# A two-layer graph attention kernel: edges in 105 slices without overlap in place of 108 with overlap, and one-hots several tiles at a time

## The diff under test

The list is cut into 105 slices of 1920 entries that do not overlap. A node whose edges straddle a boundary belongs to the slice where it ends. Its running maximum goes on in `carF`, whose first column is now the last of the slice before. Its sums go on in five steps: ScalarE copies `p_acc` to `kept_acc`; TensorE picks the straddling row out of it (`p_carry`); VectorE scales it by the exponential of the difference of the maxima (a 16th column of `alpha`, `peak` and `logit`); and TensorE adds it to the next `p_acc` before the last tile. VectorE reads `kept_acc` in place of `p_acc`. The one-hots of several tiles are one comparison of two broadcast tensors. The packing works on two parts a row in place of four, with shifts of up to 63 places in place of 31, one round of three operations more.

```diff
-SUB = 4
-ROOM = 404
-SHIFT_BITS = 5
+SUB = 2
+ROOM = 806
+SHIFT_BITS = 6
-LIST_AT = 12
+LIST_AT = 13
...
-    NC = -(-M // (CAP - HEAD))
+    NC = -(-M // CAP)
...
 # TensorE, agg_block
                         if not (isinstance(b, int) and b < 2):
-                            pe.wait_ge(s["acc_read"], b - 1)
+                            pe.wait_ge(s["kept_ok"], b - 1)
                         for t in range(T):
...
+                            if t == 2 and not (isinstance(b, int) and b == 0):
+                                pe.wait_ge(s["kept_ok"], b)
+                                pe.matmul(p_carry, pick[1 - q][:, 1:2], kept_acc[:, 0:HW], start=True, stop=True).then_inc(s["brought"], 1)
+                            if t == T - 1 and not (isinstance(b, int) and b == 0):
+                                pe.wait_ge(s["carry_in"], b)
+                                pe.matmul(p_acc[q][:, 0:HW], ident[0:1, :], carry_row[:], start=False, stop=False)
...
-                    ch.steps(NC, 3, 3, agg_block, unroll=6)
+                    ch.steps(NC, 3, 6, agg_block, unroll=6)
 # ScalarE, normed
-                        nc.scalar.copy(owned[q][:], chunk_base[:, 1, bass.ds(b, 1)])
 # ScalarE, first in agg_block for slice b - 1
+                    def keep(b, q, s=s):
+                        act.wait_ge(s["main_done"], b + 1)
+                        if not (isinstance(b, int) and b == 0):
+                            act.wait_ge(s["acc_read"], b)
+                        pick_rows(b, q)
+                        nc.scalar.copy(kept_acc[:], p_acc[q][:, 0:GW]).then_inc(s["kept_ok"], 1)
 # VectorE
                     def onehots(q, t0, t1, s=s):
-                        for t in range(t0, t1):
-                            m = vec.tensor_scalar(onehot_b[q][:, t, :], node_iota_b[:, :], dloc[:, t:t + 1], None, ALU.is_equal)
+                        wide = [P, t1 - t0, P]
+                        m = vec.tensor_tensor(onehot_b[q][:, t0:t1, :], node_iota_b[:].unsqueeze(1).to_broadcast(wide), dloc_b[:, t0:t1].unsqueeze(2).to_broadcast(wide), ALU.is_equal)
...
                     def own_step(i, b, q, r, s=s):
-                        acc = p_acc[q]
+                        acc = kept_acc
                         if i == 0:
-                            dve.wait_ge(s["main_done"], b + 1)
+                            dve.wait_ge(s["kept_ok"], b + 1)
...
+                        if later:
+                            c_before = ch.do(vec.tensor_copy(carF[:, 0:1], carF[:, P:P + 1]))
                         dve.wait_ge(s["rows_done"], b + 1)
...
-                        vec.tensor_tensor_scan(carF[:, 1:P + 1], row_pen[:, 0, :], rows[:, 0, :], -BIG, ALU.add, ALU.max)
+                        vec.tensor_tensor_scan(carF[:, 1:P + 1], row_pen[:, 0, :], rows[:, 0, :], carF[:, 0:1], ALU.add, ALU.max)
...
+                        if later:
+                            brought = alpha[0:1, T, :]
+                            cb = ch.do(vec.tensor_tensor(brought, vF[0:1, :, 0], spread[0:1, 0, 0:HEADS], ALU.max))
...
+                            cb = ch.do(vec.tensor_tensor(brought, brought, spread[0:1, 0, HEADS:2 * HEADS], ALU.add))
+                            cb = ch.do(vec.scalar_tensor_tensor(brought, brought, SLOPE, brought, ALU.mult, ALU.max))
+                            vec.scalar_tensor_tensor(peak[0:1, T, :], runmax[0:1, 0, :], SLOPE, runmax[0:1, 0, :], ALU.mult, ALU.max)
...
+                            if i == 5 and later:
+                                dve.wait_ge(s["brought"], b)
+                                share = G_all[r][0:1, T, D:HW]
+                                vec.tensor_tensor(carry_row[:, 0:D].rearrange("p (h c) -> p h c", h=HEADS), p_carry[:, 0:D].rearrange("p (h c) -> p h c", h=HEADS), share.unsqueeze(2).to_broadcast([1, HEADS, C]), ALU.mult)
+                                vec.tensor_tensor(carry_row[:, D:HW], p_carry[:, D:HW], share, ALU.mult).then_inc(s["carry_in"], 1)
```

More of the change, by code:

```diff
@@ L39 @@
 TB = 5
-HEAD = 40
-SUB = 4
-ROOM = 404
-SHIFT_BITS = 5
+SUB = 2
+ROOM = 806
+SHIFT_BITS = 6
 BIG = 1.0e30
@@ L132, in build @@
     NTURN = (TG + TURN - 1) // TURN
-    assert KT == 2 and NB * NBLK == N and NG * GRP == NB and NT * TB == NB and EC * ER == E and LP * SUB == EC and M >= CAP and NC * CE - M + 1 <= P and OV + 1 <= P and SUB * ROOM <= EC
+    assert KT == 2 and NB * NBLK == N and NG * GRP == NB and NT * TB == NB and EC * ER == E and LP * SUB == EC and NC * CAP - M + 1 <= P and SUB * ROOM <= EC
     def dram(name, shape, dt=F32):
         return nc.dram_tensor(name, shape, dt).ap()
-    dpad = dram("dpad", (NC * CE + OV + 2,))
-    spad = dram("spad", (NC * CE + OV,), I32)
+    dpad = dram("dpad", (NC * CAP + 2,))
+    spad = dram("spad", (NC * CAP,), I32)
     tables = [dram("table1", (NP, HWX)), dram("table2", (NP, HWX))]
@@ L163, in build @@
         p_mean = p_h[:, 300:300 + KT]
+        p_carry = p_expand[0:1, 128:128 + D + HEADS]
         ident = sb("ident", [P, P])
@@ L170, in build @@
         block_base = sb("block_base", [P, NB])
-        chunk_base = sb("chunk_base", [P, 2, NC])
+        chunk_base = sb("chunk_base", [P, 3, NC])
         row_iota = sb("row_iota", [P, 1])
@@ L194, in build @@
         zero_i = sb("zero_i", [1, P], I32)
-        firsts = sb("firsts", [1, 2, NC])
+        firsts = sb("firsts", [1, NC])
         base_count = sb("base_count", [1, 2, NC])
@@ L242, in build @@
         parts_rest = sb("parts_rest", [P, 2 * HEADS])
-        owned = [sb(f"owned{q}", [P, 1]) for q in range(2)]
+        pick = [sb(f"pick{q}", [P, 2]) for q in range(2)]
+        kept_acc = sb("kept_acc", [P, GW])
+        carry_row = sb("carry_row", [1, HW])
         node_iota_b = sb("node_iota_b", [P, P], BF16)
+        dloc_b = sb("dloc_b", [P, T], BF16)
         dloc = sb("dloc", [P, T])
@@ L260, in build @@
         carB = sb("carB", [HEADS, P + 1])
-        runmax = sb("runmax", [P, T, HEADS])
-        alpha = sb("alpha", [P, T, HEADS])
-        logit = sb("logit", [P, T, HEADS])
+        runmax, peak = sb("runmax", [P, T, HEADS]), sb("peak", [P, T + 1, HEADS])
+        alpha = sb("alpha", [P, T + 1, HEADS])
+        logit = sb("logit", [P, T + 1, HEADS])
         self_s = sb("self_s", [P, 8, HEADS])
@@ L336, in build @@
         L = []
+        one_layer = (("sum_ok", "hh_done", "hh_copied"), ("norm_ok", "xres_ok", "stored2"))
         for l in range(2):
@@ L340, in build @@
                 "carry_ok", "back_done", "logit_ok", "exp_ok", "prod_ok", "main_done", "acc_read", "sarg_ok", "sexp_ok",
-                "feat_ok", "ft_done", "ft_copied", "hh_done", "hh_copied", "epi_done", "norm_ok")}
-            for n in ("src_ok", "dst_ok", "xres_ok", "stored", "stored2"):
+                "feat_ok", "ft_done", "ft_copied", "hh_done", "hh_copied", "epi_done", "norm_ok", "kept_ok", "brought", "carry_in") if n not in one_layer[1 - l]}
+            for n in (n for n in ("src_ok", "dst_ok", "xres_ok", "stored", "stored2") if n not in one_layer[1 - l]):
                 d[n] = [sem(f"{n}_l{l}_{q}") for q in range(2)]
@@ L423, in pad_lists @@
                     sp.wait_ge(s_zero, 4)
[L424 to L427, removed]
+                    sp.dma_start(dpad[0:1].rearrange("(a n) -> a n", a=1), sentinel[:, 0, 0:1]).then_inc(s_pad, 16)
+                    sp.dma_start(dpad[bass.ds(1 + M, NC * CAP + 1 - M)].rearrange("(a n) -> a n", a=1), sentinel[:, 1, 0:NC * CAP + 1 - M]).then_inc(s_pad, 16)
+                    sp.dma_start(spad[bass.ds(M, NC * CAP - M)].rearrange("(a n) -> a n", a=1), zero_i[:, 0:NC * CAP - M]).then_inc(s_pad, 16)
                 def zero_tails():
@@ L530, in agg_block @@
                             store_block(b - 2, half - 1, q)
-                    ch.steps(NC, 2, 4, agg_block, unroll=6)
+                    ch.steps(NC, 2, 7, agg_block, unroll=6)
                     for b in (NC - 2, NC - 1):
@@ L534, in _ @@
                     for q in range(2):
-                        sp.wait_ge(s["stored"][q], 16 * (l + 1) * (NC // 2) + 16)
+                        sp.wait_ge(s["stored"][q], 16 * (l + 1) * ((NC + 1 - q) // 2) + 16)
                         if l == 1:
-                            sp.wait_ge(s["stored2"][q], 16 * (NC // 2) + 16)
+                            sp.wait_ge(s["stored2"][q], 16 * ((NC + 1 - q) // 2) + 16)
             with sp.Else():
@@ L643, in _ @@
                         for q in range(2):
-                            pool.wait_ge(L[0]["stored"][q], 16 * (NC // 2) + 16)
+                            pool.wait_ge(L[0]["stored"][q], 16 * ((NC + 1 - q) // 2) + 16)
                     def gather(b, half, q, third, r, s=s, l=l):
@@ L762, in turn @@
                             for t in range(KT):
-                                pe.matmul(p_mean[:, t:t + 1], f[:, t * P:(t + 1) * P], owned[q][:], start=(isinstance(b, int) and b == 0 and t == 0), stop=(isinstance(b, int) and b == NC - 1 and t == KT - 1))
```

(53 more changed lines are left out.)

30 lines of the change are left out of this document (14 added, 16 removed).

## The program it belongs to

```python
# x: (12500, 256); src, dst: 212500 edges, sorted by dst (self loops among them)
def gat_conv(x, src, dst, W, att_src, att_dst, bias, n_nodes):   # 4 heads of 64
    h = (x @ W).reshape(n_nodes, Hh, Cc)
    a_src = (h * att_src).sum(-1)
    a_dst = (h * att_dst).sum(-1)
    alpha = leaky_relu(a_src[src] + a_dst[dst])
    m = jax.ops.segment_max(alpha, dst, num_segments=n_nodes)
    e = jnp.exp(alpha - m[dst])
    denom = jax.ops.segment_sum(e, dst, num_segments=n_nodes)
    w = e / jnp.clip(denom, 1e-16)[dst]
    out = jax.ops.segment_sum(w[:, :, None] * h[src], dst, num_segments=n_nodes)
    return out.reshape(n_nodes, Hh * Cc) + bias
h1 = relu(gat_conv(layernorm(x), ...)); out = gat_conv(h1, ...)   # with one more self loop per node
x = x + out
x = x + ffn(layernorm(x))          # 8 experts, two chosen for all tokens
```

## Where the time went without the edit

| what | value |
|---|---|
| median of 3 runs | 4895.02 us |
| profiled execution, time / span | 4898.31 us / 4896.5 us |
| busy, share of the span: TensorE (PE), VectorE (DVE) | 77%, 79% |
| busy: GpSimd (POOL), ScalarE (ACT) | 64%, 35% |
| gathers: busy, mean, idle before them | 3078.2 us, 950 ns, 1040.6 us |
| mean granted TensorE clock | 0.81 of full speed |

### Its profile

How to read it: one execution, slowest core, us unless ns; L and a number is a source line. 1 busy time by engine, 2 the same in 40 slices (tenths; PEclk the granted TensorE clock), 3 DMA queues, 4 the chain that set the end, 5 groups by cost and what they waited for, 6 DMA issues and landing times.

```text
span 4896.5 us, 104082 instructions
## 1 busy us (share of the span) xinstructions
PE 3787.3 (77%) x26481; PEld 2962.9 (61%) x26481; DVE 3874.4 (79%) x18883; ACT 1736.2 (35%) x3654; POOL 3157.2 (64%) x3374
## 2 busy tenths in 40 slices
PE   8677777777777777775777777777777777779999
PEld 6455555555555555554555555555555555569998
DVE  7577777777777777776888888888888888967777
ACT  7433333333333333332333333333333333344444
POOL 5577777777777777766777777777777777600000
PEclk9788888888888888887777777777777777789999
DMA  7444444444444444444555555555555555434342
GB/s 212 126 125 123 125 122 125 122 124 123 125 122 125 124 123 124 123 110 113 142 146 142 146 141 147 142 147 141 147 142 141 146 140 146 124 90 100 84 100 72
DMA packets 400211, 629.74 MB, mean 129 GB/s; under 512 B 132992, under 2 KB 290163, under 8 KB 399855
## 3 DMA queue, kind: packets, MB, share of 16 engines
q0 software_dynamic: 155520, 438.15, 33.9%
q1 hardware_dynamic: 244351, 188.52, 14.2%
HBM read 541.28 MB, written 85.22 MB: 128 GB/s over the span
## 4 chain that ended last, share of the span: by engine, by line
PE 24%; POOL 24%; issue 22%; DVE 20%; DMA 7%; ACT 3%; DVEq 1%; SPq 0%; ACTq 0%; POOLq 0%
POOL G L654 24%; PE p_acc L814 8%; DMA G<-table,src_w 6%; PE p_acc L902 3%; PE p_st L898 3%; DVE G L1535 2%; ACT hs L1032 2%; DVE onehot_b L1334 2%; DVE x L1402 2%; PE p_rows L781 2%; PE p_h L902 1%; PE p_xt L902 1%; PE p_st L741 1%; DVE rs L1318 1%; PE p_rows L898 1%
## 5 line engine op out<-in xcount | busy, mean ns | idle before, releaser
L654 POOL DMA_INDIRECT G<-table,src_w x3240 | 3078.2, 950 | 1040.6 <-issue 942.2
L814 PE MATMUL p_acc<-G,onehot 128*128 128x265 f32 x6480 | 2083.7, 482 | 109.5 <-DVE G L1535 109.5
L814 PEld LDWEIGHTS p_acc<-G,onehot 128*128 128x128 f32 x6480 | 1517.5, 244 | 464.4 <-DVE G L1535 114.4
L1535 DVE TENSOR_TENSOR G<-G,p_h 128x512 f32<-128x512 f32 x1728 | 1049.9, 646 | 16.8 <-DVE x L1402 13.6
L1334 DVE TENSOR_SCALAR onehot_b<-node_iota_b,dloc 128x128 bf16<-128x128 bf16 x3240 | 726.9, 272 | 0.1
L741 PE MATMUL p_st<-ident_b,onehot_b 128*128 128x128 bf16 x3240 | 306.2, 247 | 407.1 <-DVE onehot_b L1334 407.0
L741 PEld LDWEIGHTS p_st<-ident_b,onehot_b 128*128 128x128 bf16 x3240 | 218.8, 110 | 518.3 <-DVE onehot_b L1334 259.6
L752 PE MATMUL p_expand<-parts_q,onehotT 128*128 128x8 bf16 x9720 | 327.7, 168 | 255.8 <-ACT onehotT L984 255.4
L984 ACT COPY onehotT<-p_st 128x1024 bf16<-128x1024 bf16 (+1 forms) x432 | 412.1, 954 | 313.4 <-PE p_st L741 304.3
L752 PEld LDWEIGHTS p_expand<-parts_q,onehotT 128*128 128x128 bf16 x9720 | 303.9, 104 | 278.1 <-ACT onehotT L984 274.9
L1008 ACT COPY hT<-p_xt 128x256 f32<-128x256 f32 x216 | 80.5, 373 | 1017.5 <-PE p_xt L765 1017.5
(11 more groups left out here) (288 smaller groups left out, 6434.2 us busy)
## 6 DMA issues: line engine op xcount, KB each, us to landing
G<-table,src_w POOLq DMA_INDIRECT x3240
hself<-table SPq DMA_DIRECT2D x216, 132.0 KB, 2.3
table<-hout SPq DMA_DIRECT2D x108, 132.0 KB, 1.8
x_d<-x SPq DMA_DIRECT2D x108, 128.0 KB, 2.5
xn_d<-xn SPq DMA_DIRECT2D x108, 128.0 KB, 2.9
xT_d<-hT SPq DMA_DIRECT2D x108, 128.0 KB
xres<-in_x SPq DMA_DIRECT2D x107, 128.0 KB, 2.5
G<-xT_d SPq DMA_DIRECT2D x25, 500.0 KB, 6.9
```

What stands on the lines that cost most here:

```text
L654: pool.indirect_dma_start(out=G[r][:, t, 0:HWX], out_offset=None, in_=tables[l], in_offset=bass.IndirectOffsetOnAxis(ap=src_w[q][:, t:t + ...
L814: m = pe.matmul(p_acc[q][:, 0:GW], onehot[q][:, t, :], G[r][:, t, :], start=(t == 0), stop=(t == T - 1))
L1535: vec.tensor_tensor(hv, hv, p_weight[:, t0:t1, :].unsqueeze(3).to_broadcast([P, t1 - t0, HEADS, C]), ALU.mult).then_inc(s["prod_ok"], 1)
```

## Timing with the edit

Run time went up by 3.1%.

The changed kernel takes 5046.52 us (median of 4 runs, 5044.6 to 5049.39), the kernel before 4896.7 us in the same series: a ratio of 1.0307, 95% interval 1.0295 to 1.032. The profiled execution took 5047.5 us, its span 5045.6 us.

The account below looks back on a forecast made before the run. GpSimd's gathers were taken to bound layer 0, VectorE and its waits layer 1. Layer 0 -56, layer 1 +104 and set-up +3 gave +51 us, rounded down a little to 4940 us; range 4855 to 5005 us.

Parts of the forecast that it names:

- Slower was forecast: Whole kernel: slower given a chance of 0.62, within 0.2% 0.09, faster 0.29.
- The step that failed: Layer 0: three slices fewer at 18.8 us each save 56 us, if the added work fits into 3.0 us.
- some 2 us of added work: Layer 0: about 2 us of added work expected, fitting into VectorE's 3.0 us a slice of waiting for gathered rows.
- fixed at 1.25 us each: Layer 0: GpSimd issues 1198 gathers in 1500 us, 1.25 us each, 18.8 us for a slice of 15.
- nearly even: VectorE's one-hots: two tiles took 0.42 us before, a product of as many elements 0.41 us.
- Layer 1 was forecast at +104 us: Layer 1: a slice grows from 18.87 to 20.4 us, 105 slices in place of 108, +104 us.
- where 0.7 was put: Layer 1: 0.7 us of added VectorE work on the path of each slice.
- the 0.8 us that was forecast for waiting: Layer 1: 0.8 us of added waiting on the path of each slice.
- 0.25 us a pass was put: TensorE's two added products of 260 columns: two passes each, at 0.25 us a pass.
- where 0.5 was put: TensorE's added products, two passes each at 0.25 us, put at 0.5 us ahead of a slice's end.
- the extra packing round: Set-up: one more round of list packing adds 3 us at most.
- The strongest way to the other side: Layer 1: copy and carry products hide, a slice grows by 0.6 us only, +10 us, kernel near 4850 us; faster given 0.29.

## Review

### Why the prediction was wrong

Slower was forecast, 4940 us, and slower it was, 5046.5 us, over 100 us beyond. The main cause of the measured outcome is that the change adds two things, each of which takes back more than three slices give: the carry of the sums (two TensorE products and VectorE's scaling between them) and the one-hot comparisons of two tensors. Without both, with the carried sums left out, the 105 slices take 4818.5 us, 78 us less than before. With the carry and one-hots made tile by tile it is 5006.1 us, with the broadcast comparisons alone in the kernel before 5012.5 us, with both 5046.5 us.

The step that failed is layer 0: that three slices give 56 us there, since some 2 us of added work fit into the 3.0 us that VectorE waits for gathers. Layer 0 became 36.8 us longer instead. It failed twice over.

- VectorE's idle time was not the slack of the loop. While VectorE waited for gathers, TensorE was at work on the slice before, and it came to the next slice's run rows (`p_rows`, without which VectorE cannot go on) with not quite 1 us to spare (76.3 us of waiting in 80 slices). The first carry product, 0.95 us of two passes, was put in front of those rows. With it VectorE waited 108.3 us there in 77 slices. Moving this one product into a gap of TensorE's own, with one-hots made tile by tile, took layer 0 from 2087.7 to 2017.7 us.
- The gathers were taken as fixed at 1.25 us each. They were counted from the kernel before, whose one-hots take a tensor and a scalar. With comparisons of two tensors a gather went from 948 to 986 ns in the kernel before, and GpSimd, which had no room, needed 62.6 us more for layer 0. The longer ones are those that run beside a comparison, 1060 ns against 948. The one-hots were judged by VectorE's time alone, and by that they were indeed nearly even.

In layer 0 the two do not add up: a slice follows the longer of two limits, and they came out alike, about 19.4 us a slice for the loop with tile by tile one-hots and 19.4 to 19.8 us for the gathers with broadcast ones (how much longer a gather gets differs from kernel to kernel, as the comparisons fall beside it or not). Undoing only one of the two therefore shows little: layer 0 became 13.6 us shorter with the one-hots undone and 16.5 us longer without the carry products, and only both together brought it to 2015.6 us.

Layer 1 was forecast at +104 us, and it is +103.0 us. The sum came out by some luck, since its parts were off. Between 2500 and 4100 us VectorE is busy for 17.6 us a slice in place of 16.4 (1365.38 us over 1165/15 slices, 1389.54 over 1272/15), 1.2 us more where 0.7 was put. Its wait for the sums grew by the 0.8 us that was forecast for waiting, from 11.2 to 71.8 us in all, and its wait for the rows that ScalarE scales for the self loops shrank by 0.3 us. In layer 1 the carry products cost 104.4 us when the one-hots are made tile by tile, about 1 us a slice. By the traces with and without them (2500 to 4100 us) VectorE is busy for 0.5 us more a slice, 0.4 us of it the scaling, and its wait for the copied sums grows by 0.8 us a slice (81.9 us in 1180/15 slices against 22.5 us in 1250/15), while its other waits shrink a little. Moving the first product did not shorten this layer, as VectorE waited only 3.7 us in all for the run rows there. The second one, 0.63 to 0.7 us just ahead of the slice's last tile and of the copy, is left as the likely cause of the longer wait; it was not moved or taken out by itself, so that stays open.

The carry products were mis-sized, and this belongs to the step that failed: 0.25 us a pass was put, from full products in a stretch of layer 1 whose granted clock was 1.00 (2.4 GHz; 3024.4 to 3026.3 us before). In layer 0 the first one ran at a granted clock of 0.50 (1.2 GHz; 1511.3 to 1512.3 us after), right behind the slice's first four full products, which ran at 0.50 too, and took 0.95 us for its two passes where 0.5 was put. The second took 0.63 us in the same slice.

That the extra packing round would add at most 3 us held: the first gather starts 0.4 us later. The 9.0 us after the last gather were not foreseen. The kernels with both carry products show about 10 us there, those without them at most 3.4; by which step was not traced.

The strongest way to the other side was that the copy and the products hide behind other work in layer 1, so that a slice there grows by 0.6 us only. For the products it did not come about. For ScalarE's copy it nearly did: with the copy and the carried maximum kept and both other additions undone, layer 0 ran at the gathers' pace, and a slice of layer 1 grew by 0.26 us (2008.4/105 against 2038.0/108).

The mean granted clock of TensorE in layer 0 fell from 0.83 to 0.79, but that fall is no cause: the run of 4818.5 us had 0.79 there as well.

### What to carry to other kernels

- Idle time of one engine is not the room that a loop has. Before work is put on another engine, read that engine's own wait at the point where it hands the next result back, and put the new work into a gap of that engine rather than in front of the handover.
- Where an engine without room sets the pace, a change of operands on a neighbour can lengthen its instructions. Compare the mean duration of the pacing instruction, not only the count of instructions of the engine that was edited.
- Price an added TensorE product from rows at the granted clock of the place where it will stand. Here a pass of some 260 columns took 0.25 us in one place, at 1.00, and 0.48 us in the other, at 0.50.
- When two limits lie close together, undoing one shows almost nothing. Undo both, and each alone, before one is called harmless.

### What the runs showed of the hardware

VectorE's comparisons of two tensors in SBUF lengthened GpSimd's indirect gathers: 948 ns with a tensor and a scalar per partition, 969 with two tensors and one tile an operation, 986 with several tiles, 999 and 1020 in two of the kernels with 105 slices. These are means of 400 to 1900 us. In the two kernels of 108 slices with such comparisons only the gathers that overlap one are longer: 1001 ns with one tile, 1060 ns with several, against 948 ns for the rest. The change brings a second operation of this kind: `num` reads `hs` and `kept_acc`, both in SBUF, and the gathers beside it took 1009 ns on average where those beside `num` took 948 ns before, with `p_acc` in PSUM. No run undoes that alone, and its size varies with the kernel (1115 ns without the carry products, 951 ns with the one-hots made tile by tile as well). The Trainium skill says in "SBUF — State Buffer", section "Who interferes with whom", that a VectorE instruction with two inputs in SBUF contends with a GpSimd instruction that reads SBUF, since the second input comes through the shared read interface. The longer durations fit that if the gather, which takes its row numbers from `src_w` in SBUF, counts as such an instruction; no run here separates the read interface from other causes.

A TensorE product with a single output row cost as much as a full one at the same granted clock. The first carry product picks one row from 260 columns; over the whole run its passes took 590 to 637 ns each (a pass begins before the one ahead of it has ended, so two came to about 0.95 us). Full products of 128 rows took 648 ns and more where the granted clock was 0.50 (1.2 GHz) and 384 to 389 ns where it was 1.00 (2.4 GHz). The windows of one slice after (stretch and its length in us; busy us of TensorE's products and weight loads, VectorE, ScalarE and GpSimd; granted clock; DMA share; GB/s), and the products (count, ns min/median/max, first and last start):

```profile
1509.10:1511.30 2.20, 2.13 (x5) 1.24 (x6) 2.20 (x5) 1.55 (x1) 1.59 (x3) 0.50 0.68 215
1511.30:1512.30 1.00, 1.00 (x4) 0.13 (x3) 0.81 (x3) 0.00 (x0) 0.70 (x2) 0.50 0.61 161
1517.40:1519.40 2.00, 2.00 (x11) 1.45 (x10) 1.77 (x8) 0.00 (x0) 1.70 (x2) 1.00 0.47 118
```

```profile
L820 PE MATMUL p_acc<-G,onehot x4: 648/648/807, 1509.2 to 1510.7; 128*128 128x265 f32 x4
L820 PE MATMUL p_acc<-G,onehot x8: 384/386/389, 1517.3 to 1518.9; 128*128 128x265 f32 x8
L810 PE MATMUL p_expand<-kept_acc,pick x416: 590/600/637, 213.7 to 4430.1; 128*1 128x260 f32 x139
```

The first two rows are of the first and the last window, the third is of the whole run. The granted clock was still 1.00 from 1505.8 to 1507.0 us and was 0.50 from 1508.1 us, after TensorE had waited for 1.28, 1.31 and 1.10 us within some 6 us; from the first window shown to the last it worked without a gap, and the clock rose again. Over the whole run the means are 614 ns for the passes of one row and 469 ns for full ones. That difference is one of the granted clock and not of the product: full products ran at either level, while all passes of the small one took 590 ns or more. Where the small product was moved elsewhere in TensorE's order, the shortest of its passes took 379 ns.
